# Attention scores with two heads in a 32-partition slot, the first norm applied on ScalarE, and a new order of the attention steps

## What was changed

Queries and keys: a slot of 32 partitions now holds two heads (8 + 8 channels, and the 16 rope rows that both use). The keys of 8 heads are one projection of 128 columns; the queries are projected apart for the first and the second head of each slot, with zeros in the other's rows. A sequence has 3 projections of 6 matmuls (keys, and queries twice) where it had 4, each into one bank, and 2 score steps of 8 heads ("macros") where it had 4 of 4 heads. A score matmul has the two heads' queries side by side: 512 columns for the first 128 keys, and 2 x 128 for the second 128 keys, in a second set that goes into the same four banks after the first set is clipped. A macro has 24 score matmuls, three clips of 1024 elements a partition and three exponentials of 1024, where two units had 48 matmuls, four clips and four exponentials of 768. Two macros' probabilities are held; queries and keys are held for three sequences, where two were.

The first norm of each tile of phase 1: VectorE forms minus mean times reciprocal deviation for the tile's four blocks (128x4), and ScalarE applies scale and bias in four activations of 128x128. The statistics of the third norm are taken in two parts, and the order of the attention steps is new on each engine: TensorE has one projection, the weighing of the macro before and other work between the first and the second set of scores.

```diff
-SLOT_COLS = DH + ROPE * (DR // 2)
+MACROS = 2 * SEQS
+SIDES = 3
+STEPS = SIDES * SEQS
+RING = 3
...
-FIRST_BANKS = (1, 2, 3, 4, 1, 6, 1, 6)
+FIRST_BANKS = (1, 2, 3, 4, 5, 6)
...
+        def norm_shift(dve, norm, t, par):
+            if t >= NT:
+                return
+            dve.wait_ge(norm.rstd, t + 1)
+            if t >= 2:
+                dve.wait_ge(norm.ready, (t - 1) * TB)
+            dve.scalar_tensor_tensor(shift[:, par, :], moments[:, par, :, 0], -1.0, rstd[:, par, :],
+                                     ALU.mult, ALU.mult).then_inc(norm.shift, 1)
+
+
+        def norm_scaled(act, norm, t, par):
+            if t >= NT:
+                return
+            act.wait_ge(norm.shift, t + 1)
+            if t >= 2:
+                act.wait_ge(norm.turned, t - 1)
+            xt = blocks(t)
+            for j in range(TB):
+                act.activation(xn[:, par, j, :], xt[:, j, :], ACT.Identity, bias=shift[:, par, j:j + 1],
+                               scale=rstd[:, par, j:j + 1]).then_inc(norm.ready, 1)
...
-            def low_half(s, u):
-                r = s * 8 + u
-                b, g = u // 4, u % 4
+            def low_half(r):
                 pool.wait_ge(a_hi, r + 1)
-                pool.tensor_tensor(dense[:, b, 1:4:2, g, :], rot[:, u % 2, :].rearrange("p (k t) -> p k t", k=2),
-                                   dense[:, b, 0:4:2, g, :].bitcast(F32), ALU.subtract).then_inc(a_lo, 1)
+                pool.tensor_tensor(slots(r, LO), rot[:, r % 2, :], slots(r, HI).bitcast(F32), ALU.subtract).then_inc(a_lo, 1)
...
+                    norm_scaled(act, norms[0], s + 1, 1 - par)
...
...
+            def exp_first(k, pair):
+                act.wait_ge(a_cl, 3 * k + pair + 1)
+                p = probs_first[:, k % 2, 2 * pair:2 * pair + 2, :, :].rearrange("p q i t -> p (q i t)")
+                act.activation(p, p, ACT.Exp, scale=12.0 ** -0.5).then_inc(a_p, 1)
+
+
+            def exp_second(k):
+                act.wait_ge(a_cl, 3 * k + 3)
+                p = probs_second[:, k % 2, :, :, :].rearrange("p q i t -> p (q i t)")
+                act.activation(p, p, ACT.Exp, scale=12.0 ** -0.5).then_inc(a_p, 1)
+
+
+            def high_half(r):
+                n = r // SIDES
+                act.wait_ge(a_qk, r + 1)
+                if n >= RING:
+                    act.wait_ge(a_s, 3 * HALVES * (n - RING + 1))
+                act.activation(slots(r, HI), rot[:, r % 2, :], ACT.Copy).then_inc(a_hi, 1)
...
-                for u in range(8):
-                    k = (s - 1) * 8 + u
-                    n, v = SEQS * (s - 2) + u // 4, u % 4
-                    if live(s) and u == (2 if s else 4):
+                for m in range(MACROS):
+                    k = (s - 1) * MACROS + m
+                    n = SEQS * (s - 2) + m // 2
+                    if live(s) and m == (1 if s == 1 else 2) and s <= 1:
                         copy_v(s, par)
                     if live(s - 1):
-                        exps(k)
+                        exp_first(k, 0)
+                    if live(s) and s > 1 and m == 1:
+                        copy_v(s, par)
+                    if live(s - 1):
+                        exp_first(k, 1)
+                    if m % 2 and is_seq(n):
+                        copy_oT(n)
+                    if m == (3 if s < NT else 1) and live(s - 4):
+                        copy_logits(s - 4)
                     if live(s):
-                        high_half(s, u)
-                    if v == 2 and is_seq(n):
-                        copy_oT(n)
-                    if u == (3 if s < NT else 1) and live(s - 4):
+                        high_half(s * STEPS + steps_at(m)[0])
+                    if live(s - 1):
+                        exp_second(k)
+                    if live(s) and m % 2 == 0:
+                        high_half(s * STEPS + steps_at(m)[1])
+                    if m == 0 and live(s - 2):
+                        copy_av(s - 2, par, 3)
+                    if m >= 1 and live(s - 1):
+                        copy_av(s - 1, 1 - par, m - 1)
+                    if m == (1 if s < NT else 0) and live(s - 4):
                         turned_last(s - 4)
-                    if u == (5 if s < NT else 3) and live(s - 4):
-                        copy_logits(s - 4)
-                    if s == NT and u == 3:
+                    if s == NT and m == 1:
                         own_high_part()
-                    if s == NT and u == 6:
+                    if s == NT and m == 3:
                         turned_last(s - 3)
-                    if s == NT and u == 7:
                         copy_logits(s - 3)
-                    if u == 1 and live(s - 2):
-                        copy_av(s - 2, par, 3)
-                    if u == 6 and live(s + 1):
+                    if m == 3 and live(s + 1):
                         turned_high_part(s + 1, 1 - par)
-                    if live(s - 1) and u in (3, 5, 7):
-                        copy_av(s - 1, 1 - par, u // 2 - 1)
 
 
             def copy_v(t, par):
...
-                    norm_apply(dve, norms[0], s + 1, 1 - par)
+                    norm_shift(dve, norms[0], s + 1, 1 - par)
...
-            def rotate(s, u):
-                r = s * 8 + u
+            def rotate(r):
                 dve.wait_ge(a_proj, r + 1)
                 if r >= 2:
                     dve.wait_ge(a_lo, r - 1)
-                dve.tensor_tensor(rot[:, u % 2, :], ps[:, project_bank(r), :], cst[:, C_TABQ:C_TABQ + 2 * T], ALU.mult).then_inc(a_qk, 1)
+                at = C_TABQ if r % SIDES else C_TABK
+                dve.tensor_tensor(rot[:, r % 2, :].rearrange("p (k t) -> p k t", k=HALVES),
+                                  ps[:, project_bank(r), :].rearrange("p (k t) -> p k t", k=HALVES),
+                                  cst[:, at:at + T].unsqueeze(1).broadcast_to([P, HALVES, T]), ALU.mult).then_inc(a_qk, 1)
...
-            def clip(k, pair):
-                if k >= 4 and pair == 0:
-                    dve.wait_ge(a_av, k // 2 - 1)
-                dve.wait_ge(a_s, 2 * k + pair + 1)
-                dve.scalar_tensor_tensor(probs[:, k % 4, 2 * pair:2 * pair + 2, :], ps[:, 2 + 2 * pair:4 + 2 * pair, 0:KEPT], -CLIP, limits,
+            first_limits = cst[:, C_LIM:C_LIM + T].unsqueeze(1).broadcast_to([P, 4, T])
+            second_limits = cst[:, C_LIM + T:C_LIM + 2 * T].unsqueeze(1).broadcast_to([P, 4, T])
+
+
+            def clip_first(k, pair):
+                if k >= 2 and pair == 0:
+                    dve.wait_ge(a_av, k - 1)
+                dve.wait_ge(a_s, 3 * k + pair + 1)
+                dve.scalar_tensor_tensor(probs_first[:, k % 2, 2 * pair:2 * pair + 2, :, :].rearrange("p q i t -> p (q i) t"),
+                                         ps[:, 2 + 2 * pair:4 + 2 * pair, :].rearrange("p q (i t) -> p (q i) t", i=2), -CLIP, first_limits,
+                                         ALU.max, ALU.min).then_inc(a_cl, 1)
+
+
+            def clip_second(k):
+                dve.wait_ge(a_s, 3 * k + 3)
+                dve.scalar_tensor_tensor(probs_second[:, k % 2, :, :, :].rearrange("p q i t -> p q (i t)"), ps[:, 2:6, 0:T], -CLIP, second_limits,
                                          ALU.max, ALU.min).then_inc(a_cl, 1)
...
-                for u in range(8):
-                    k = (s - 1) * 8 + u
-                    n, v = SEQS * (s - 2) + u // 4, u % 4
+                for m in range(MACROS):
+                    k = (s - 1) * MACROS + m
+                    n = SEQS * (s - 2) + m // 2
                     if live(s - 1):
-                        clip(k, 0)
-                    if v == 0 and is_seq(n - 1):
+                        clip_first(k, 0)
+                    if m % 2 == 0 and is_seq(n - 1):
                         add_blocks(n - 1)
                     if live(s - 1):
-                        clip(k, 1)
-                    if v == 1 and is_seq(n):
+                        clip_first(k, 1)
+                    if live(s):
+                        rotate(s * STEPS + steps_at(m)[0])
+                    if live(s - 1):
+                        clip_second(k)
+                    if live(s) and m % 2 == 0:
+                        rotate(s * STEPS + steps_at(m)[1])
+                    if m % 2 == 0 and is_seq(n):
                         normalise(n)
-                    if v == 3 and is_seq(n - 1):
+                    if m % 2 and is_seq(n - 1):
                         block_stats(n - 1)
                         if n % SEQS == 0:
                             keep_moments(n // SEQS - 1)
-                    if live(s):
-                        rotate(s, u)
-                    if s == NT and u == 4:
+                    if s == NT and m == 2:
                         own_low_part()
-                    if u == 1 and live(s + 1):
-                        norm_stats(dve, norms[2], s + 1, 1 - par, [])
-                    if s == 0 and u == 4:
+                    if m == 0 and s == 0:
```

(176 more changed lines are left out.)

107 lines of the change are left out of this document (47 added, 60 removed).

## The computation

```python
def _L1_attn_ref(x, W_DQ, W_UQ, W_QR, W_DKV, W_UK, W_UV, W_KR, W_O):   # 16 heads, D_H = 8, rope part 4
    c_q = x @ W_DQ
    Qc = (c_q @ W_UQ).reshape(B, S, N_HEADS, D_H).transpose(0, 2, 1, 3)
    Qr = rope((c_q @ W_QR).reshape(B, S, N_HEADS, D_HR).transpose(0, 2, 1, 3))
    c_kv = x @ W_DKV
    Kc = (c_kv @ W_UK).reshape(B, S, N_HEADS, D_H).transpose(0, 2, 1, 3)
    Kr = broadcast(rope((x @ W_KR)[:, None, :, :]))                      # one for all heads
    V = (c_kv @ W_UV).reshape(B, S, N_HEADS, D_H).transpose(0, 2, 1, 3)
    scores = jnp.einsum('bhqd,bhkd->bhqk', concat([Qc, Qr]), concat([Kc, Kr]))
    scores = jnp.where(causal, jnp.clip(scores, -80.0, 80.0), -jnp.inf)
    weights = jax.nn.softmax(scores / sqrt(12), axis=-1)
    return jnp.einsum('bhqk,bhkd->bhqd', weights, V) ... @ W_O

x = x + _L0_attn_ref(_layernorm(x), ...)     # token mixing, decayed sums over time
x = x + _L0_ffn_ref(_layernorm(x), ...)      # gated hidden layer of 384
x = x + _L1_attn_ref(_layernorm(x), ...)
x = x + _L1_ffn_ref(_layernorm(x), ...)      # 8 experts, gates above a global k-th value
```

## Where the time went without the edit

| what | before |
|---|---|
| time, median of 3 runs (lowest to highest) | 525.26 us (522.57 to 526.06) |
| the profiled execution's own time; its span on the slowest core | 527.48 us; 525.7 us |
| busy over the span: PE, DVE, ACT, POOL | 80%, 81%, 51%, 48% |
| 40 to 80 us (phase 1): busy PE, DVE, ACT, POOL of 40.00 us | 29.97, 38.98, 9.18, 19.15 |
| 330 to 360 us (phase 3): busy PE, DVE, ACT, POOL of 30.00 us | 27.67, 24.59, 20.58, 18.39 |
| one tile of phase 3 (a clip at 296.66 and the same one at 327.31 us in the chain that ended last) | 30.65 us |
| the 6 matmuls of one unit's projection, as pieces of that chain | 1.20 to 1.58 us |
| 16 of the 32 matmuls that weigh two units' values, the same | 1.44 us |
| granted TensorE clock, 240 to 390 us | 0.94 to 1.00 |

### One profiled run, no edit

The page is one execution under the profiler, slowest core; times in us unless marked ns, Lnnn a source line. Parts: engine busy times, 40 slices in busy tenths (PEclk is TensorE's granted clock), DMA queues, the critical chain, the costliest instruction groups (busy, mean ns, idle before and its releaser), DMA issues.

```text
span 525.7 us, 10999 instructions; the slowest of 8 cores (518.2 to 525.7 us)
## 1 busy us (share of the span) xinstructions
PE 422.6 (80%) x4235; PEld 329.9 (63%) x4235; DVE 427.6 (81%) x984; ACT 267.1 (51%) x435; POOL 253.7 (48%) x251
## 2 busy tenths in 40 slices
PE   4877776665977877998989899998999888889771
PEld 1656655543865866676767677776777656666551
DVE  4799999969899764887898869788887765689997
ACT  2232222221233234676767766676777655458672
POOL 1244454515335171646349465664735432556564
PEclk9999999986899985898999999898999976889997
DMA  7811111162121269200000000000000000000000
GB/s 222 269 41 40 40 42 41 72 209 80 40 81 40 82 214 322 105 2 3 2 2 1 2 2 3 1 2 2 1 2 2 2 2 1 0 1 1 1 2 20
DMA packets 9987, 26.27 MB, mean 50 GB/s; under 512 B 816, under 2 KB 2352, under 8 KB 9680
## 3 DMA queue, kind: packets, MB, share of 16 engines
q1 hardware_dynamic: 9936, 25.57, 14.5%
HBM read 16.92 MB, written 8.65 MB: 49 GB/s over the span
## 4 chain that ended last, share of the span: by engine, by line
DVE 39%; PE 37%; issue 12%; POOL 5%; ACT 1%; DVEq 0%; POOLq 0%; ACTq 0%
DVE probs L933 10%; PE ps L1292 9%; PE ps L1266 7%; PE ps L1308 6%; DVE xn L330 4%; DVE search_halves L1092 3%; DVE sa L790 2%; DVE rec L793 2%; DVE rot L908 2%; PE ps L1368 2%; DVE small L1105 2%; PE ps L1322 2%; PE ps L1353 2%; POOL rstd L319 1%; PE ps L337 1%
## 5 line engine op out<-in xcount | busy, mean ns | idle before, releaser
L933 DVE SCALAR_TENSOR_TENSOR probs<-ps,cst 128x768 f32<-128x768 f32 x128 | 117.5, 950 | 47.4 <-PE ps L1292 47.4
L630 ACT ACTIVATE probs<-probs 128x768 f32<-128x768 f32 x128 | 108.1, 845 | 62.5 <-DVE probs L933 61.6
L510 POOL TENSOR_TENSOR dense<-rot,dense 128x512 fp32r<-128x512 f32 x64 | 81.8, 1283 | 110.2 <-ACT dense L638 110.2
L1292 PE MATMUL ps<-dense 24*128 24x256 f32 (+1 forms) x1536 | 61.8, 293 | 16.2 <-DVE probs L933 15.7
L1292 PEld LDWEIGHTS ps<-dense 24*128 24x128 f32 x1536 | 53.2, 195 | 28.4 <-issue 24.6
L1308 PE MATMUL ps<-probs,vx 128*32 128x256 f32 (+1 forms) x1024 | 60.5, 359 | 2.8 <-ACT ot L714 2.5
L503 POOL TENSOR_TENSOR hl<-h,hh 128x512 fp32r<-128x512 f32 x32 | 41.2, 1288 | 27.7 <-ACT hh L655 27.4
L330 DVE TENSOR_SCALAR xn<-x,moments,rstd 128x128 f32<-128x128 f32 x72 | 46.6, 756 | 6.4 <-POOL rstd L319 6.4
L638 ACT ACTIVATE dense<-rot 128x512 fp32r<-128x512 f32 x64 | 39.8, 623 | 23.3 <-DVE rot L908 22.4
L319 POOL TENSOR_TENSOR rstd<-vareps,minus_half 128x4 f32<-128x4 f32 x24 | 24.5, 1019 | 55.3 <-DVE vareps L312 55.2
L908 DVE TENSOR_TENSOR rot<-ps,cst 128x512 f32<-128x512 f32 x64 | 43.4, 679 | 3.7 <-PE ps L1266 3.7
(11 more groups left out here) (180 smaller groups left out, 987.0 us busy)
## 6 DMA issues: line engine op xcount, KB each, us to landing
expert_weights_split<-halves SPq DMA_DIRECT2D x16, 512.0 KB, 2.8
raw<-w_dram SPq DMA_DIRECT2D x2, 2048.0 KB, 10.6
w1h<-expert_weights_split SPq DMA_DIRECT2D x4, 512.0 KB, 10.7
w1l<-expert_weights_split SPq DMA_DIRECT2D x4, 512.0 KB, 12.3
w2h<-expert_weights_split SPq DMA_DIRECT2D x4, 512.0 KB, 12.6
w2l<-expert_weights_split SPq DMA_DIRECT2D x4, 512.0 KB, 14.3
cst<-consts_dram SPq DMA_DIRECT2D x1, 833.5 KB, 8.7
wts<-weights_in_dram SPq DMA_DIRECT2D x1, 576.0 KB, 6.3
```

What stands on the lines that cost most here:

```text
L510: pool.tensor_tensor(dense[:, b, 1:4:2, g, :], rot[:, u % 2, :].rearrange("p (k t) -> p k t", k=2), dense[:, b, 0:4:2, g, :].bitcast(F32), ...
L630: act.activation(p, p, ACT.Exp, scale=12.0 ** -0.5).then_inc(a_p, 1)
L933: dve.scalar_tensor_tensor(probs[:, k % 4, 2 * pair:2 * pair + 2, :], ps[:, 2 + 2 * pair:4 + 2 * pair, 0:KEPT], -CLIP, limits, ALU.max, AL ...
L1292: mm = pe.matmul(ps[:, 2 + h, at:at + T - first_key], dense[rows, b, keys, g, first_key:first_key + P], dense[rows, b, queries, g, first_k ...
```

## Measured

The edit saved 5.0% of the run time.

| what | before | after |
|---|---|---|
| time, median | 525.66 us (522.57 to 531.39, 4 runs) | 498.26 us (497.47 to 499.31, 4 runs) |
| ratio after to before, 95% interval | | 0.950 (0.945 to 0.955) |
| the profiled execution's own time; span of the slowest core | 527.48; 525.7 us | 498.50; 496.7 us |
| busy over the span: PE, DVE, ACT, POOL | 80, 81, 51, 48% | 79, 80, 53, 47% |

The kernel is 27.4 us faster; 487 us (475 to 505) was forecast. The next table cuts the execution at instructions that both kernels have: medians of the eight cores, from the first and last start of each tile's instructions in the trace.

The account below looks back on a forecast made before the run. Phase 1 was taken as bound by VectorE, phase 3 by TensorE together with the hand-over of the four score banks. From 525.3 us, 12 (phase 1) and 26 (phase 3: 25 plus 1 at its start) came off: 487 us, 475 to 505.

Parts of the forecast that it names:

- The sum of 487 us: Whole kernel: 525.3 less 12 (phase 1) and 26 (phase 3) gives 487 us, range 475 to 505.
- Phase 1: Norm off VectorE, which bounds phase 1: 1.8 of 2.3 us counted a tile, over about seven tiles, 12 us gained.
- the longer chain over ScalarE: Phase 1: statistics, GpSimd, VectorE, ScalarE, turning lie in a chain, so only 1.8 of the 2.3 us a tile count.
- The small instruction that replaced the norm: Phase 1, VectorE: one small instruction replaces the four norm applications of 2.49 us and takes about 0.2 us.
- Phase 3, the length of a tile: Phase 3: 27 us a tile instead of 30.65; 3.6 us over seven full tiles, 25 us.
- sums of 20.5 to 23 us: Phase 3, a tile: bank hand-over 20.5 us, VectorE some 23 us, TensorE 23 us.
- the two TensorE terms: Phase 3, a tile: fewer projections save 2.4 us of TensorE, fewer score matmuls 2.9 us more.
- Phase 3, projections: TensorE in phase 3: a tile loses two of eight projections, 1.2 us or more each, so 2.4 us.
- Phase 3, scores: TensorE in phase 3: pace set by matmul number; four macros at about 1.1 us, not eight units at 0.91, save 2.9.
- The chain of the banks: Phase 3: hand-over of the four score banks takes 5.1 us a macro, 20.5 a tile, plus work between the score sets.
- The way to slower that I named: Phase 3: TensorE's work between score sets not covered by clips; tile 32.4 us, kernel 539 us; chance of slower 0.02.
- The end: After phase 3's attention: the search and the experts behind it stay as they were, no change.

## Review

### Why the forecast held, and where its terms were off

The kernel became 27.4 us faster (525.66 to 498.26 us, ratio 0.950). The main causes are two. First, with the norm's application off VectorE, phase 1, which VectorE fills, lost 15.5 us. Second, a tile of phase 3 (second attention) lost TensorE's work: at the full clock its busy time went from 26.90 to 23.27 us and the tile from 30.04 to 26.75 us; from the first clip to the last the phase lost 15.3 us. With the norm put back on VectorE alone the kernel took 513.88 us, 15.6 us more. With a third of the projections computed twice, so that TensorE had the old number of them, it took 507.89 us, 9.6 us more. With the score matmuls split by head again it took 505.25 us, 7.0 us more. At the full clock these two make 1.41 and 1.07 us of tile 5's 3.3; the other 0.8 us, with fewer clips and exponentials among the candidates, was not tried apart. The end of phase 3 gave 6.7 us back.

The sum of 487 us was 11 us too low, inside its range of 475 to 505. Its mechanisms were right in the main and its terms missed in both directions: phase 1 gave 3.5 us more than forecast, phase 3 up to its last clip about 8 us less (2.4 at its start and 15.3 in the clips, of 26), and its end 6.7 us less. That the total lay no further off is in part luck.

**Phase 1: 12 us were forecast, 15.5 measured.** The reading was right that VectorE sets the tile (busy 38.98 of 40 us) and that the four applications cost it 2.49 us. Two things were mis-sized. I took off half a microsecond a tile for the longer chain over ScalarE; it didn't hold anything up. And VectorE's scans became faster, which I had not seen. VectorE and GpSimd in one tile before (L458 is GpSimd's subtraction, L790 the scans):

```profile
58.93 1.09 POOL L458 TENSOR_TENSOR xTl<-xT,xTh 128x512 fp32r<-128x512 f32 x1 [2.51 <-ACT xT L559]
...
59.18 1.97 DVE L790 TENSOR_TENSOR_SCAN sa<-decay,kv 128x256 f32<-128x256 f32 x2
```

And after:

```profile
56.48 1.26 DVE L849 TENSOR_TENSOR_SCAN sa<-decay,kv 128x256 f32<-128x256 f32 x2
...
57.86 1.09 POOL L505 TENSOR_TENSOR xTl<-xT,xTh 128x512 fp32r<-128x512 f32 x1 [2.26 <-ACT xT L604]
```

Before, GpSimd's subtraction ran into the first scan, and the pair took 1.97 us; after, it comes behind both, and they take 1.26 us. Over the whole trace of before, six of the sixteen scans ran beside that subtraction and took 1.39 to 1.59 us, the others 0.66 to 0.68. After, on the slowest core, none took over 0.69. The small instruction that replaced the norm takes 0.57 us beside GpSimd's cast (0.16 us where GpSimd is idle), not 0.2. So the tile lost 2.44 us: 2.49 for the norm and 0.71 for the scans, less 0.5 for the new instruction and some 0.2 of new gaps. The Trainium skill, page "SBUF — State Buffer", section "Who interferes with whom", says that a VectorE instruction with two SBUF inputs contends with a GpSimd instruction that reads SBUF; by that rule the trace agrees, with 1.97 against 1.26 us.

**Phase 3, the length of a tile: right at the full clock, not at the clock that was granted.** I forecast 27 us instead of 30.65, that is 3.6 us a tile over seven tiles. At the full clock tile 5 went from 30.04 to 26.75 us, 3.3 us less. But 27 us was a judgement above sums of 20.5 to 23 us, not itself a sum, and one of the two TensorE terms behind it failed (below); that it came out so close is partly luck. And many tiles have a stretch at half the clock. Before, such a stretch made tile 5 only 0.6 us longer: TensorE's busy time grew by 1.45 us (26.90 to 28.35), but its idle time fell from 3.14 to 2.30. After, it makes a tile 1.6 us longer: the busy time grew by 1.57 us (23.27 to 24.84) and the idle time stayed (3.48 and 3.49). So a tile with one such stretch gained 2.3 us (30.65 to 28.33), and one with two about 1 (29.67 against 30.64 us in the medians of tile 7). The seven tiles lost 13.8 us together, where 25 were forecast. That a stretch at the low clock costs more after the change stands in no term of the forecast.

**Phase 3, projections: right as a mechanism.** Two of eight projections fewer were put at 1.2 us each, a value from a stretch partly at half the clock; at the full clock six matmuls take 0.70 us. Repeating 12 of them a tile made the tile 1.41 us longer (28.16 against 26.75 us), so the change gained about that much there at the full clock, not 2.4.

**Phase 3, scores: the step that failed.** I read the 0.91 us of 24 small matmuls as set by their number, and put 24 large ones at 1.1 us where 48 had taken 1.8: 2.9 us less a tile. But their pace goes mostly by the columns. The 12 matmuls of 512 columns take TensorE 0.91 us until the next matmul starts, the 12 of 256 columns 0.56 us: 1.47 us a macro for the same columns that took 2 x 0.84 before. That is 0.2 us less for a macro (eight heads), 0.8 us a tile, and not 2.9. Splitting them by head again made a tile 1.07 us longer. In phase 1 a matmul of 512 columns over all 128 rows has a pace of 0.235 us; four side by side, 32 rows each, come 0.076 us apart, 3.1 times as fast. The Trainium skill, page "TensorE: Matmul & The Clock Gate", section "Measured speedup vs the span model", has 3.07 times for four row tiles of 512 columns; the trace agrees, and an estimate from that page's figure (12 x 0.235 and 12 x 0.118 us over 3.07) would have been 1.38 us a macro, against 1.47 measured.

**Phase 3, a new wait between tiles, not foreseen.** The new order leaves the input of the next tile late. VectorE, ScalarE and TensorE after, core 1, between two tiles:

```profile
268.17 0.86 DVE L321 BATCH_NORM_STATS2 stats<-x 128x6 f32<-128x128 f32 x4
268.86 0.37 ACT L773 ACTIVATE ot<-ps 128x256 f32<-128x256 f32 x1
269.12 0.59 ACT L642 ACTIVATE axh<-ps 128x512 fp32r<-128x512 f32 x1
...
269.74 0.69 DVE L937 TENSOR_TENSOR axl<-ps,axh 128x512 fp32r<-128x512 f32 x1 [0.72 <-ACT axh L642]
270.35 1.22 DVE L995 SCALAR_TENSOR_TENSOR probs_first<-ps,cst 128x1024 f32<-128x1024 f32 x1
...
270.58 0.30 PE L1351 MATMUL ps<-wqkv_hi,axh 128*128 128x128 f32 x1 [1.47 <-DVE axl L937]
```

ScalarE copies the turned input (L642) behind the second exponential and another copy; VectorE waits for it, and clips the scores that are already there only afterwards; TensorE stands 1.47 us. TensorE's waits for this input between 210 and 355 us (us in total, times, longest), after:

```profile
PE ps L1351 <- DVE axl L937: 7.7, 5, 1.6
```

And before:

```profile
PE ps L1266 <- DVE axl L878: 1.7, 5, 0.4
```

That is 1.2 us a tile more. How much of it is lost time is not shown: at the full clock TensorE's idle time in tile 5 grew by only 0.34 us (3.14 to 3.48), as other waits became shorter. The seam is the largest wait that is new; I did not run it by itself.

**The chain of the banks: right as a mechanism.** I had the score banks' hand-over and TensorE's work as two bounds of nearly the same size. Work on either side turned out to count: 1.4 us of added TensorE work a tile cost 1.41 us, and second clips shorter by 2.1 us a tile, together with second exponentials shorter by 1.7 (one head's values used for both heads), gave 1.35 us, both at the full clock. The two parts of the latter were not tried apart, and 0.9 us of it lies at the seam, behind ScalarE's copy. The way to slower that I named, work between the two sets of scores not covered by the clips, is real (VectorE waits 22.8 us for the second set between 230 and 400 us). At the full clock it is under 1 us in three of a tile's four macros and 1.29 in the other; in a stretch at the low clock it was 2.21 us in one macro.

**The end: 0 was forecast, 6.7 us were lost.** The stretch from the last clip to the search went from 25.3 to 32.0 us. In the new order TensorE has logits in its queue that wait 2.60 us for a copy on ScalarE, behind the last exponential, and the last sequences' out-projection and turning stand behind them. With these logits moved behind the turning the stretch was 26.9 us and the kernel took 494.87 us, 3.4 us less than the changed one.

### What to carry to other kernels

Before crediting fewer and larger instructions, find out whether their pace goes by number or by columns: the next instruction's start tells it, and four-way row tiles of 256 to 512 columns went mostly by columns here. Compare the same tile at the same granted clock, and price the low clock apart: at 1.00 a tile gained 3.3 us here, at 0.94 2.3. Where one set of PSUM banks goes back and forth between two engines, look for savings on both. When the order of the work is changed, read the first and the last tile and the seam between two tiles apart: here TensorE's wait at each seam grew by 1.2 us, and the end lost 6.7 us, of which one moved group of matmuls won back 5.1 (3.4 us of the kernel's time).

### What the hardware showed that I had not expected

- A scan of 256 columns with both inputs in SBUF takes 0.67 us alone and up to 1.59 us when GpSimd's 512-element subtraction of SBUF tiles runs beside it.
- TensorE's granted clock makes tiles of the same work differ by 11% in the changed kernel: 26.75 us at 1.00, 28.33 at 0.94 and 29.68 at 0.88, about 1.5 us for each stretch at 1.2 GHz. In the kernel before, the same tile took 30.04 us at 1.00 and 30.65 at 0.94: there TensorE's idle time took up more than half of it. On core 4 one such stretch (294.0 to 297.4 us) began shortly after TensorE had stood 1.61 us at the seam between tiles; at the seam before, it stood 1.47 us and the clock stayed at 2.4 GHz.
- With a shorter second clip and exponential the clock stayed at 1.00 for four tiles running on all eight cores, and that run was 22 us faster, of which 1.35 us a tile is the gain at equal clock. Whether the shorter work kept the clock up was not tried.
